# Reordering the queues of a fused recurrent-attention and gate kernel: centrings, a turn of k, its decay, and sums of weights

**Trace summary.** The page is one execution under the profiler, slowest core; times in us unless marked ns, Lnnn a source line. Parts: engine busy times, 40 slices in busy tenths (PEclk is TensorE's granted clock), DMA queues, the critical chain, the costliest instruction groups (busy, mean ns, idle before and its releaser), DMA issues.

```text
span 1512.1 us, 25945 instructions
## 1 busy us (share of the span) xinstructions
PE 1365.5 (90%) x10409; PEld 856.7 (57%) x10409; DVE 990.4 (66%) x1497; ACT 584.1 (39%) x1139; POOL 648.6 (43%) x532
## 2 busy tenths in 40 slices
PE   5999989979999899898998989999899888999998
PEld 2676666645645556465564645656455464665655
DVE  7885475766757658477574765848567585676836
ACT  6872243423434234242342423433234343333421
POOL 2526573555404454254440544435434252345333
PEclk9999999989999999999999999999999999999999
DMA  9431103021030200202003030030301203010000
GB/s 367 162 112 49 72 16 105 1 72 49 15 105 1 94 25 16 105 1 102 18 15 104 2 107 13 15 105 1 119 2 44 76 15 105 1 64 29 29 29 28
DMA packets 33432, 90.32 MB, mean 60 GB/s; under 512 B 10529, under 2 KB 10785, under 8 KB 33314
## 3 DMA queue, kind: packets, MB, share of 16 engines
q1 hardware_dynamic: 33024, 88.65, 16.8%
q10 hardware_dynamic: 290, 0.02, 0.0%
HBM read 71.85 MB, written 16.81 MB: 59 GB/s over the span
## 4 chain that ended last, share of the span: by engine, by line
PE 51%; DVE 16%; POOL 13%; issue 9%; DMA 8%; ACT 2%; SPq 1%; DVEq 0%; POOLq 0%; ACTq 0%
PE ring L705 11%; PE ring L679 11%; PE ring L746 6%; PE ring L731 5%; DMA y<-in_x_turned 5%; PE ring L879 5%; POOL sq L2180 4%; POOL xt L2202 3%; DVE b_lo L1253 3%; PE att_ps L783 2%; DMA norm_out<-norm_pair 2%; PE att_ps L833 2%; DVE arena L1394 2%; POOL sq L2176 2%; PE ring L795 2%
## 5 line engine op out<-in xcount | busy, mean ns | idle before, releaser
L746 PE MATMUL ring<-b_hi,qkv_q 128*128 128x256 f16 x1216 | 279.4, 279 | 0.0
L746 PE MATMUL ring<-b_lo,qkv_q 128*128 128x256 f16 x1216 | 279.3, 279 | 0.0
L2202 POOL TENSOR_TENSOR xt<-xt,gate_even 128x512 f32<-128x512 f32 x58 | 89.8, 1557 | 250.2 <-DVE gate_even L1441 250.1
L879 PE MATMUL ring<-proj_q,o_hi 128*128 128x512 fp8e4 x496 | 189.7, 382 | 6.1 <-DVE o_lo L1421 6.1
L879 PE MATMUL ring<-proj_q,o_lo 128*128 128x512 fp8e4 x496 | 189.3, 382 | 0.0
L1359 DVE TENSOR_TENSOR gate_odd<-gate_odd,lam_k 128x512 f32<-128x512 f32 x52 | 73.9, 1460 | 95.2 <-PE ring L795 94.8
L746 PEld LDWEIGHTS ring<-b_hi,qkv_q 128*128 128x128 fp8e4 x1216 | 123.2, 101 | 18.4
L746 PEld LDWEIGHTS ring<-b_lo,qkv_q 128*128 128x128 fp8e4 x1216 | 121.9, 100 | 18.7
L2176 POOL TENSOR_TENSOR sq<-sq,cols 128x1024 f32<-128x1024 f32 x29 | 55.0, 1896 | 167.1 <-DVE b_lo L1253 158.7
L2180 POOL TENSOR_TENSOR sq<-sq 128x1024 f32<-128x1024 f32 (+1 forms) x58 | 117.7, 2029 | 4.5
L1843 ACT ACTIVATE gate_even<-gate_even 128x512 f32<-128x512 f32 x60 | 37.6, 629 | 189.5 <-DVE gate_even L1284 189.5
(11 more groups left out here) (257 smaller groups left out, 3308.0 us busy)
## 6 DMA issues: line engine op xcount, KB each, us to landing
xt<-in_x SPq DMA_DIRECT2D x62, 512.0 KB, 6.8
out<-xt SPq DMA_DIRECT2D x31, 512.0 KB, 2.7
raw<-in_qkv_w SPq DMA_DIRECT2D x24, 512.0 KB, 15.7
y<-in_x_turned SPq DMA_DIRECT2D x14, 512.0 KB, 6.3
y_odd<-in_x_turned SPq DMA_DIRECT2D x14, 512.0 KB, 7.6
raw<-in_ffn_w SPq DMA_DIRECT2D x8, 512.0 KB, 9.7
norm_rows<-norm_out SPq DMA_DIRECT2D x14, 256.0 KB, 6.0
raw<-in_proj_w SPq DMA_DIRECT2D x6, 512.0 KB, 4.5
```

Of the source, the lines that this page charges most:

```text
L746: ins = pe.matmul(ring[:, b, e * BT:(e + 1) * BT], qkv_q[:, cb, o:o + P], part[:, cb, :], start=(cb == 0 and part is b_hi), stop=(cb == NC ...
L879: ins = pe.matmul(ring[:, b, :], part[:, cb, :], proj_q[:, cb, cs], start=(cb == 0 and k == 0), stop=(cb == NCB - 1 and k == 1))
L2202: pool.tensor_tensor(o, o, gate_of(i)[:, c, cs], ALU.add).then_inc(s_add, 1)
```

**Starting point.**

- median of three runs: 1512.87 us
- the profiled execution's own time: 1513.33 us
- its span in the profile: 1512.1 us
- TensorE (PE) busy: 1365.5 us, 90%
- VectorE (DVE) busy: 990.4 us, 66%
- ScalarE (ACT) busy: 584.1 us, 39%
- GpSimd (POOL) busy: 648.6 us, 43%
- mean granted TensorE clock: 0.965
- addition of the input to a half of the output, on GpSimd (x58): 1557 ns each
- scaling of the output norm, VectorE to GpSimd to PE: GpSimd waits 86.2 us in 30 places for VectorE's part

**Computes.**

```python
def _weight_quant(w):                      # ternary weights, one scale per matrix
    scale = 1.0 / jnp.clip(jnp.mean(jnp.abs(w)), 1e-05, None)
    q = jnp.clip(jnp.round(w * scale), -1.0, 1.0) / scale
    return w + jax.lax.stop_gradient(q - w)

# B, N, DIM = 4, 1024, 1024; H = 16 heads of D = 64; chunks of T = 128 tokens
xn = _layernorm(x)
h = _rmsnorm(xn, qkv_norm_w, eps)
qkv = h @ _weight_quant(qkv_w).T           # q, k, v: (B, N, H, D)
mask = jnp.where(diff >= 0, jnp.exp(-s[:, None, None] * diff), 0.0)
def step(S, qkv_c):                        # scanned over the 8 chunks of a sequence
    qi, ki, vi = qkv_c
    scores = jnp.einsum('bhtd,bhsd,hts->bhts', qi, ki, mask)
    intra = jnp.einsum('bhts,bhsd->bhtd', scores, vi)
    cross = jnp.einsum('bhtd,ht,bhde->bhte', qi, lam_t, S)
    o = scale * (intra + cross)
    kv = jnp.einsum('bhtd,ht,bhte->bhde', ki, lam_rev, vi)
    return (lam_T * S + kv, o)
out = _rmsnorm(_rmsnorm(outs, norm_w, 1e-06), proj_norm_w, eps) @ _weight_quant(proj_w).T
g = _silu(xn @ ternary(ffn_weight).T + ffn_bias)
return x + out * g
```

**Patch.** It reorders instructions; no arithmetic is added or removed.

- Sums of k: VectorE's two centrings for the next pair stand behind both sums of k (from pair 3 on), and TensorE does v's p1 ahead of k's p4. At pairs 1 and 2 the centrings and the gating change places too.
- The second turned k: TensorE turns it ahead of product p6, and its two banks come ahead of those of the ffn's products; its decay stands on VectorE ahead of the taking of p6 and the weighting of o.
- GpSimd makes the diagonal of the output scale (output_scale) ahead of the two additions of the output; on VectorE the second chunk's norm statistics come later.
- The sums of k's weights (T1 to T4) are spread over other places on GpSimd, and TensorE waits for each where it is first used. The load of the turned tokens is issued ahead of that of the tokens after next.

```diff
--- before.py
+++ after.py
@@ -499,8 +499,9 @@
             ring_uses += [("proj", i - 1, 1, 0), ("k product", i, "p1"), ("k product", i, "p5"), ("proj", i - 1, 1, 1)]
             ring_uses.append(("k product", i, "p6"))
             ring_uses += [("v product", i, "p1"), ("v product", i, "p5"), ("v product", i, "p6")]
-            ring_uses += [("k", i, 0, 0), ("k", i, 0, 1), ("product", i, "p1"), ("product", i, "p6")]
-            ring_uses += [("k", i, 1, 0), ("k", i, 1, 1), ("product", i, "p5"), ("proj", i, 0, 0), ("proj", i, 0, 1)]
+            ring_uses += [("k", i, 0, 0), ("k", i, 0, 1), ("k", i, 1, 0), ("k", i, 1, 1)]
+            ring_uses += [("product", i, "p1"), ("product", i, "p6"), ("product", i, "p5")]
+            ring_uses += [("proj", i, 0, 0), ("proj", i, 0, 1)]
         ring_uses += [("proj", NB - 1, 1, h) for h in range(HALF + 1)]
         ring_n = {use: n for n, use in enumerate(ring_uses)}
 
@@ -709,9 +710,9 @@
 
             def k_product(i, name):
 
-                if (i, name) == (BY_TOKENS, "p1"):
-                    pe.wait_ge(s_kwsum, 4)
                 part, weights = FACTORS[name]
+                if i == BY_TOKENS and weights in ("T1", "T2", "T4", "T3"):
+                    pe.wait_ge(s_kwsum, ("T1", "T2", "T4", "T3").index(weights) + 1)
                 if part in Y_SUMS:
                     pe.wait_ge(s_bslo, of_b_sum(i, part))
                 if name in ("p1", "p5"):
@@ -900,8 +901,8 @@
                 if c == 0:
                     v_product(i, "p4")
                     product(i, "p1")
+                    turn_k(i, 1)
                     product(i, "p6")
-                    turn_k(i, 1)
                 else:
                     product(i, "p5")
                     product(i, "p7")
@@ -1026,8 +1027,8 @@
                 project_out(i - 1, 1, 1)
                 k_product(i, "p3")
                 k_product(i, "p7")
+                v_product(i, "p1")
                 k_product(i, "p4")
-                v_product(i, "p1")
                 v_product(i, "p5")
                 v_product(i, "p2")
                 v_product(i, "p6")
@@ -1460,12 +1461,12 @@
                     add_v(i, 1)
                     mask_scores(i, 0)
                     begin_z12(i)
+                    if not is_last(chunk(i, 1)):
+                        decay_k_tokens(i, 1)
                     go_on_z12(i)
                     weight_o(i, 0, 0)
                     weight_o(i, 0, 1)
                     add_state(i, 0)
-                    if not last:
-                        decay_k_tokens(i, 1)
                     take_z11(i)
                     return
                 mask_scores(i, 1)
@@ -1638,13 +1639,13 @@
                     if i > 1:
                         for name in Y_SUMS:
                             low_b_sum(i, name)
-                    centre(i + 1, 0)
+                    if i == 1:
+                        centre(2, 0)
+                    gate_out(i - 1, 1, 1)
                     if i > 1:
-                        centre(i + 1, 1)
-                    gate_out(i - 1, 1, 1)
-                    if i == 1:
-                        centre(i + 1, 1)
-                    else:
+                        centre(i + 1, 0)
+                    centre(i + 1, 1)
+                    if i > 1:
                         add_v(i, 0)
                 attention(i, 0)
                 attention(i, 1)
@@ -1654,8 +1655,6 @@
                     norm_stats(i + 1, 0)
                 for name in Y_SUMS:
                     sum_b(i, name)
-                if more:
-                    norm_stats(i + 1, 1)
                 output_scale(i - 1, 1)
                 for name in Y_SUMS:
                     low_b_sum(i, name)
@@ -1663,20 +1662,21 @@
                 low_part(i, "a22")
                 sum_y(i, "S1")
                 split_o(i - 1, 1)
+                if more:
+                    norm_stats(i + 1, 1)
                 sum_y(i, "S3")
                 low_part(i, "a11")
                 sum_y(i, "S2")
+                gate_out(i - 1, 1, 0)
                 low_part(i, "a12")
                 sum_y(i, "S4")
-                gate_out(i - 1, 1, 0)
                 for name in Y_SUMS:
                     low_part(i, name)
-                if more:
-                    centre(i + 1, 0)
                 gate_out(i - 1, 1, 1)
                 add_k(i, 0)
                 add_k(i, 1)
                 if more:
+                    centre(i + 1, 0)
                     centre(i + 1, 1)
                 if not is_last(chunk(i, 0)):
                     decay_k_tokens(i, 0)
@@ -2099,6 +2099,8 @@
                 if name == "T1":
                     pool.wait_ge(s_wout, w_n[proj_loads[-1]])
                     pool.wait_ge(s_ffn, of_ffn(1, 1, 1))
+
+                    pool.wait_ge(s_olo, chunk(0, 1) + 1)
                 else:
                     pool.wait_ge(s_wsum, ("T1", "T2", "T4", "T3").index(name))
                 one, other = {"T1": ("w12", "w11"), "T2": ("w22", "T1"), "T4": ("w21", "T2"), "T3": ("w22", "w12")}[name]
@@ -2214,11 +2216,15 @@
                             sum_k_weights(name)
                     if i > 1:
                         bias_z(i)
+                    if i == BY_TOKENS - 1:
+                        sum_k_weights("T4")
+                    if i == 1:
+                        for name in ("T1", "T2"):
+                            sum_v_weights(name)
                     decay_q(i, 1, 0)
                     decay_q(i, 1, 1)
                     if i == 1:
-                        for name in ("T1", "T2", "T4"):
-                            sum_v_weights(name)
+                        sum_v_weights("T4")
                 else:
                     output_scale(i, 0)
                     if i == 1:
@@ -2267,9 +2273,9 @@
             pool.memset(state, 0.0).then_inc(s_state0, 1)
             for i in range(NB):
                 if i > 0:
+                    output_scale(i - 1, 1)
                     add_out(i - 1, 0, 0)
                     add_out(i - 1, 0, 1)
-                    output_scale(i - 1, 1)
                     if i + 1 < NB:
                         norm_scale(i + 1, 0)
                         norm_scale(i + 1, 1)
@@ -2277,8 +2283,7 @@
                         for name in ("T1", "T2", "T4", "T3"):
                             sum_weights(name)
                     if i == BY_TOKENS:
-                        for name in ("T4", "T3"):
-                            sum_k_weights(name)
+                        sum_k_weights("T3")
                     add_out(i - 1, 1, 0)
                     add_out(i - 1, 1, 1)
                     decay_q(i, 0, 0)
@@ -2369,12 +2374,12 @@
                 store(i - 1, 0)
                 if i + 1 < NB:
                     spread_norm(i + 1)
+                if 2 < i + 1 < NB:
+                    for c in range(CHUNKS):
+                        load_turned(i + 1, c)
                 if i + 2 < NB:
                     load_x(i + 2, 0)
                     load_x(i + 2, 1)
-                if 2 < i + 1 < NB:
-                    for c in range(CHUNKS):
-                        load_turned(i + 1, c)
                 load_x_out(i, 0)
                 store(i - 1, 1)
                 load_x_out(i, 1)
```

**After the run.** The kernel now needs 7.7% less time.

The kernel after took 1395.72 us (median of four runs, 1395.24 to 1395.97) against 1510.57 us before (1503.64 to 1520.11): a ratio of 0.9235, 95% interval 0.9183 to 0.9288, or 115 us less. The forecast was 1375 us.

What follows compares the result with a forecast made beforehand. The prediction took TensorE to set the time in the steady pairs, busy 550 of 606 us, the rest mostly three recurring stalls plus a 0.96 clock. Gains 39.8 + 38.8 + 20 + 7.9 + 40 = 147 us, less 9 allowed: 1375 us, range 1345 to 1425.

Steps and rivals of the forecast that it cites:

- First stall: Steady pairs: k's last product waits for k's sums behind a centring on VectorE; 39.8 us in all, predicted to go whole.
- Second stall: Steady pairs: taking the product after the first outputs waits behind the second turned k's decay; 38.8 us, to go whole.
- Third stall: Spread of the output scale waits for GpSimd behind two additions; 23.9 us plus 5.9 elsewhere, of which 20 us counted.
- Sums of k's weights, 7.9 us: At the first pair by tokens: the weights' sums, counted as a gain of 7.9 us.
- Clock, 40 us: TensorE's granted clock of 0.96 costs 49 us in thirteen pairs; without stalls 40 us should return.
- 147 us of the sum: Whole kernel: predicted gains 39.8 + 38.8 + 20 + 7.9 + 40 us, giving 1366 us before the allowance.
- 9 us for stalls that survive or appear: Whole kernel: allowance of 9 us set against the predicted gain, moving the forecast from 1366 to 1375 us.
- The way to a slower time: Turned tokens or spread norms land later, VectorE sits in centrings; TensorE stalls over 12 us more a pair, near 1530 us; slower 0.02.

**Why the prediction was right, and where 20 us went missing.**

**The main cause.** From the third pair on, the kernel had three stalls of TensorE in each pair of chunks, and the change removes all three; each costs its length and a loss of clock. In the profiled executions the span fell by 117.9 us: 39.8 us of waiting for the sums of k, 38.8 us for the taking of the first ffn product, 29.8 us (23.9 + 5.9) for the diagonal of the output scale, 7.9 us for sums of k's weights and 4.4 us of two small waits went; 36.1 us of a new wait, for a bank that ScalarE has to fill first, and 2.3 us of a small one came; and the same 10409 matmuls kept TensorE busy 35.8 us less. That adds up to 118.1 us. With the centrings put back alone the kernel took 1471.74 us in place of 1395.72, with the second turn of k and its decay put back 1453.27, with the output scale and the norm statistics put back 1420.81.

**First stall, "goes whole": right.** The prediction had the sums of k freed from the centring that waits for its transfer. No such wait is left, and putting back the centrings (with a product of v behind k's) brings 53.7 us of wait and 23.2 us of TensorE's busy time.

**Second stall, "goes whole": right in the wait.** The product after the first outputs waited behind the decay of the second turned k. Putting turn and decay back brings 38.8 us of wait, the number of before, and 17.8 us of busy time. But the change is not only a reordering, as its description has it: it also leaves this decay out in the last pair of each sequence, 8 multiplications on VectorE (52 before, 44 after). In those four of the thirteen pairs, with 2.8 us of stall each, either may be the cause; in the other nine only the order changed. And by these rows the stall's length goes with GpSimd's work: in each pair the decay's two halves took 4.2 to 4.9 us beside GpSimd's sums of squares and take 1.28 us in the new place, a difference slightly larger than the stall of 2.8 to 3.5 us. Whether the old place without GpSimd's work beside it would have done as well was not run.

**Third stall, 20 us: too small.** The spread of the output scale waited for a diagonal that GpSimd makes. The stall was taken to remain in part, as VectorE's half of the scale was late too. But the change moved VectorE's norm statistics out of its way as well, and all 29.8 us went. With GpSimd's order and the statistics put back 24.6 us return; the other 5.2 us, a single wait ahead of the first pair by tokens, went by another part of the change that no run puts back. With the statistics put back (and the gating of the last chunk, see below), 9.9 us of it stayed.

**Sums of k's weights, 7.9 us: right in the wait.** It is gone, though the first pair by tokens then waited 5.7 us in the new wait. The sums' new places were put back in no run.

**Clock, 40 us: right in kind.** The prediction took most of an estimated 49 us to return once TensorE stops waiting. 35.8 us returned, and with the new stall out of the way too, 50.6 us (1365.5 to 1314.9), at a mean granted clock of 1.00. Whether the clock falls behind one given stall differs from pair to pair. In the kernel after, the stall that ended at 733.37 us was followed by 16 matmuls in 5.31 us, at 0.68 of the 2.4 GHz (part of the stretch at the 1.2 GHz level), and the like one that ended at 817.52 us by 16 matmuls in 3.63 us, at 1.00 (the chain that ended last, and windows of the kernel after; busy of PE, PEld, DVE, ACT, POOL, then clock):

```profile
733.37 5.31 PE ring L732 x16
...
817.52 3.63 PE ring L732 x16
```
```profile
733.40:738.70 5.30, 5.30 (x17) 2.08 (x18) 1.18 (x2) 1.20 (x2) 0.00 (x0) 0.68 0.00 0
817.50:824.00 6.50, 6.48 (x30) 2.94 (x31) 1.23 (x3) 1.94 (x3) 0.00 (x0) 1.00 0.00 0
```

The Trainium skill ("TensorE: Matmul & The Clock Gate", section "HAM oscillation — how this bites in real kernels") describes a kernel that waits in every round of its loop and starts every round at half clock. By that, stalls that recur cost more than their length; the traces agree in this, with 8.1 to 23.2 us of busy time beside 21.4 to 53.7 us of wait. They do not agree that every round starts slow: after the stall that ended at 817.52 us the clock stayed at 1.00.

**The step that failed: what was left out of the sum.** The 147 us of the sum, cut by 9 us for stalls that survive or appear, came to 138 us against 115 measured. None of the stalls it named survived; what appeared was four times the allowance. What it did not look at was one line of the diff, the gating of the last chunk moved ahead of the fourth activation sum (S4) on VectorE. The gating waits for a projection on TensorE, the sum waits behind it, ScalarE's split of the sum waits for that, and behind the split stands ScalarE's copy of an earlier product into k's third bank (the seed), to which TensorE adds: a new wait of 36.1 us in 13 pairs, 2.5 us in a usual one. With that line alone put back the kernel took 1356.15 us, 39.6 us less than with it: 25.4 us of wait and 14.8 us of busy time. Of the 1.73 us by which the wait then shrinks in a usual pair, 0.87 is the sum itself, which takes 0.69 us alone and 1.56 us beside the addition on GpSimd that the gating releases. Set against the terms of the sum, in the profiled executions, the third stall gave 9.8 us more, small waits 4.4 us more and the clock 4.2 us less, and the new waits took 38.4 us. Of the rival causes, the norm statistics, which also moved into the chain ahead of that sum, account for the 10.7 us of wait then left: with them put back too the seed is on time, but the diagonal is late by 9.9 us, and the kernel took 1355.68 us.

**The way to a slower time** that was named, a later transfer of the turned tokens with the centrings waiting ahead of other work, came true in its first half and cost nothing. The load did start later: 0.03 us after VectorE's last split of the sums in the kernel before (705.29 against 705.26 us), 3.06 us after it in the kernel after (654.70 against 651.64 us). With the centrings back in their old place TensorE waited 53.7 us in all for the sums of k behind them, against 39.8 us in the kernel before. But behind the sums, the centrings have time to spare. In the kernel with the gating put back one of them waits 2.25 us for its data, and the decay behind it still waits for TensorE, not TensorE for it (VectorE's timeline of that kernel):

```profile
646.66 1.35 DVE L1164 TENSOR_TENSOR y<-y,norm_rows 128x1024 f32<-128x1024 f32 x1 [2.25 <-DMA y<-in_x_turned]
...
652.73 1.29 DVE L1360 TENSOR_TENSOR gate_odd<-gate_odd,lam_k 128x512 f32<-128x512 f32 x2 [1.06 <-PE ring L796]
```

What stays open: how the clock's loss divides over single stalls. It was only read as a sum for each kernel, and no run had a stall of a chosen length. Nor was the order of the loads put back, or the product of v ahead of k's last product without the centrings.

**What to carry to other kernels.**

In a kernel of fixed lists, price every moved line by what it waits for and who stands behind it, those moves too that seem to be only filling: here one moved line took back 39.6 us of what the others gave. An instruction that waits for the busiest engine belongs behind whatever that engine is about to need. And where TensorE stalls in every round, count the stall and, beside it, a loss of clock, which in these runs was four to six tenths of its length. Look, too, at what a moved instruction will stand beside: S4 took more than twice as long beside an addition on GpSimd (1.56 us in place of 0.69), and the decay took a third of its time away from GpSimd's sums of squares (1.28 us in place of 4.23).

**What the runs showed of the hardware that was not expected.**

- The kernels with the shortest waits are steadier: 1355.12 to 1356.43 us in eight runs of two kernels on two chips, clock 1.00. The kernel before, on the same two chips, took 1515.39 to 1539.15 us. The clock of its first run was 0.960 on one chip and 0.953 on the other. Waits alone do not decide it: the kernel after has 36.1 us of one wait and took 1395.24 to 1395.97 us. So a ratio against a kernel with stalls carries that kernel's own spread: 0.8924 and 0.8839 stand for 1356.15 and 1355.68 us.
- The same multiplication of 128x512 f32 on VectorE takes 681 ns or up to 2829 ns; the slow ones of the kernel before stood beside GpSimd's sums of squares (4.23 us for two, with GpSimd busy 4.14 of 4.30 us in that stretch). The Trainium skill ("GPSIMD Engine Reference", section "8. Key points") says that GpSimd shares its SBUF interfaces with VectorE and contends with instructions of two SBUF inputs; the trace agrees, as this multiplication has two. So moving an instruction can shorten it, or lengthen it.
- The write of 2 KB of norms takes 8.3 us from issue to landing, longer than a load of 512 KB of turned tokens (6.7 us). SyncE waits for it before it issues the norm rows, so it holds up all that stands behind it in SyncE's list.
